# Load order of the head, merge weights multiplied inside the scan, and new turns of TensorE and GpSimd in a two-layer Mamba kernel

**Profiler page.** How to read it: one execution, slowest core, us unless ns; L and a number is a source line. 1 busy time by engine, 2 the same in 40 slices (tenths; PEclk the granted TensorE clock), 3 DMA queues, 4 the chain that set the end, 5 groups by cost and what they waited for, 6 DMA issues and landing times.

```text
span 3082.1 us, 42458 instructions; the slowest of 8 cores (3032.1 to 3082.1 us)
## 1 busy us (share of the span) xinstructions
PE 2389.0 (78%) x13184; PEld 1680.4 (55%) x13184; DVE 2654.5 (86%) x2393; ACT 2364.2 (77%) x3849; POOL 2391.4 (78%) x1158
## 2 busy tenths in 40 slices
PE   4977787888787887888878777878877799873279
PEld 1545665666666666566666565655666322431269
DVE  3857999999999999999999999999999654699634
ACT  1447999899999999999998998999988333388512
POOL 1318999999999999999999999999999553401340
PEclk6889999999999999999999999999999655775579
DMA  5151111212211112111111121111112772346430
GB/s 136 61 142 44 46 46 45 56 35 61 57 35 56 50 40 56 50 47 56 46 45 56 35 59 54 41 56 46 35 46 60 184 173 58 131 171 234 159 86 10
DMA packets 89471, 224.03 MB, mean 73 GB/s; under 512 B 14324, under 2 KB 20190, under 8 KB 88319
## 3 DMA queue, kind: packets, MB, share of 16 engines
q1 hardware_dynamic: 85024, 208.34, 23.5%
q0 software_dynamic: 4224, 12.98, 1.5%
HBM read 144.56 MB, written 76.71 MB: 72 GB/s over the span
## 4 chain that ended last, share of the span: by engine, by line
POOL 39%; DVE 23%; issue 15%; PE 14%; ACT 2%; another core or an unknown queue 2%; DMA 2%; SPq 2%; DVEq 1%; POOLq 0%; ACTq 0%
POOL arena L715 35%; DVE arena L1157 15%; PE bank L1488 3%; PE bank L1489 3%; DVE arena L1127 3%; PE bank L1566 3%; POOL arena L696 3%; DVE arena L1244 2%; ACT arena L998 1%; PE bank L1532 1%; SPq L520 1%; POOL carry L701 1%; DMA arena<-in_win 1%; DVE arena L1223 1%
## 5 line engine op out<-in xcount | busy, mean ns | idle before, releaser
L1157 DVE TENSOR_TENSOR_SCAN arena<-bank,carry,arena 128x512 f32<-128x512 f32 x1728 | 2045.6, 1260 | 59.5 <-ACT bank L895 58.6
L715 POOL TENSOR_TENSOR arena<-arena 128x1536 f32<-128x1536 f32 x576 | 1976.5, 3456 | 0.0
L1437 PE MATMUL bank<-cst,arena 128*128 128x128 f32 x10368 | 1288.6, 281 | 353.9 <-DVE arena L1157 340.3
L1437 PEld LDWEIGHTS bank<-cst,arena 128*128 128x128 f32 x10368 | 1186.9, 145 | 672.9 <-DVE arena L1157 536.9
L895 ACT ACTIVATE bank<-arena,aneg 128x512 f32<-128x512 f32 x1728 | 1193.3, 691 | 106.8 <-DVE arena L1157 104.1
L905 ACT ACTIVATE arena<-bank,cct 128x384 f32<-128x384 f32 x1152 | 651.5, 566 | 67.7 <-PE bank L1437 66.7
L1432 PE MATMUL bank<-arena,cst 128*128 128x512 f32 x648 | 343.0, 613 | 5.0 <-ACT arena L877 4.8
L696 POOL TENSOR_TENSOR arena<-arena 128x512 f32<-128x512 f32 x108 | 138.4, 1281 | 57.2 <-DVE arena L1145 57.2
L1244 DVE TENSOR_TENSOR_SCAN arena<-arena 128x768 f32<-128x768 f32 x88 | 155.3, 1807 | 5.6 <-ACT arena L998 2.9
L1532 PE MATMUL bank<-arena 96*128 96x384 f32 x288 | 130.7, 617 | 33.2 <-DVE arena L1227 31.5
L1566 PE MATMUL bank<-y,w 128*128 128x384 f32 x576 | 112.4, 347 | 34.0 <-issue 34.0
(11 more groups left out here) (133 smaller groups left out, 1935.0 us busy)
## 6 DMA issues: line engine op xcount, KB each, us to landing
arena<-bc_d SPq DMA_DIRECT2D x144, 512.0 KB, 4.7
h_d<-arena SPq DMA_DIRECT2D x96, 384.0 KB, 2.4
arena<-u_d SPq DMA_DIRECT2D x54, 256.0 KB, 3.9
arena<-u_d SPq DMA_DIRECT2D x54, 128.0 KB, 4.1
z_d<-arena SPq DMA_DIRECT2D x18, 256.0 KB, 2.3
u_d<-arena SPq DMA_DIRECT2D x4, 1152.0 KB, 6.5
yf_d<-arena SPq DMA_DIRECT2D x18, 256.0 KB, 4.0
yb_d<-arena SPq DMA_DIRECT2D x18, 256.0 KB, 4.0
```

The costliest lines, as they stand in the source:

```text
L715: pool.tensor_tensor(dbu[:, g % DBU_RING, ks, :], du[:, c % 2, ks, :], b, ALU.mult).then_inc(dBu_ready, 1)
L1157: dve.tensor_tensor_scan(h[:, g % H_RING, k, :], DA[k % 2][:, :], dbu[:, g % DBU_RING, k, :], carry[:, n, k:k + 1], ALU.mult, ALU.add).the ...
L1437: return pe.matmul(to, of, ident, start=first, stop=True, is_transpose=True, skip_group_check=True)
```

**Starting point.**

| what | value |
|---|---|
| median of 3 runs | 3092.23 us (3085.75 to 3100.26) |
| the profiled execution, time / span | 3083.91 us / 3082.1 us |
| spans of the cores | 3032.1 to 3037.5 us (die 0), 3071.2 to 3082.1 us (die 1) |
| busy share of the span | DVE 86%, POOL 78%, PE 78%, ACT 77%, weight loads 55% |
| busy from 1000 to 2000 us (inside the scan) | POOL 99.0%, DVE 97.2%, ACT 92.4%, PE 80.5% |
| chain that ended last | POOL 39%, DVE 23%, issue 15%, PE 14% |

**Computes.**

```python
# x: (2, 96, 96, 96); layer 0, a selective scan (L = 9216 positions, 768 channels, 16 states)
x1 = x + L0(gn(x))
#   xx, z = split(gn(x) @ W_in); xc = silu(depthwise_conv3x3(xx))
#   xl = [xc, xc, reversed xc, reversed xc]
#   x_dbl = xl @ W_x;  delta = softplus(x_dbl[:6] @ W_delta + b_delta);  B, C = the rest of x_dbl
#   h[n] = exp(delta * A[n]) * h[n] + delta * xl * B[n];   y = sum_n C[n] * h[n] + D * xl
#   L0 = (layernorm(sum of the four ways) * silu(z)) @ W_out
# layer 1, four directions of an S6 scan, merged
out = x1 + L1(gn(x1))
#   y_k = (C * h_k) @ yw.T + yb;  y_cat = [y_1 .. y_4]
#   L1 = ((y_cat @ mw.T + mb) * sigmoid(y_cat @ gw.T + gb)) @ ow.T + ob
```

**Modification.** In the head, the image comes first, in six pieces; the constants come on ScalarE's queue. The taps arrive as one row and TensorE spreads them over the partitions, by a product with a column of ones. The normalised image is written half by VectorE, half by ScalarE, and the ten projections of the tap sums stand before z. The merge product leaves the head: its eight parts and four biases are made one per chunk in chunks 1 to 12 of the scan ("folds"). In TensorE's turns, the three products of xdbl are spread over two steps, and the additions of softplus parts stand behind the third and fourth turn. GpSimd makes du for two channel groups at once and keeps the carries of two states at once.

```diff
-SC_RING = 12
+SC_RING = 8
+IMAGE_PIECES = 6
+FOLD_STEP = N - 1
         # folded(c): c in 1..12 -> (direction, part 0 or 1, or 2 for the bias)
         @block.sync
-            sp.dma_start(ybt[:, :], yb).then_inc(merge_parts_in[0], 16)
-            sp.dma_start(p_yw, yw.rearrange("(k p) m -> p k m", p=128)).then_inc(merge_parts_in[0], 16)
-            for half, arrived in enumerate(merge_parts_in):
-                part = wt[half * 2 * LAT:(half + 1) * 2 * LAT, :]
-                sp.dma_start(p_wt[:, 4 * half:4 * half + 4, :], part.rearrange("(k p) m -> p k m", p=128)).then_inc(arrived, 16)
-            for half, arrived in enumerate(image_in):
-                at = bass.ds(half * L // 2, L // 2)
+            for i, arrived in enumerate(image_in):
+                at = bass.ds(i * L // IMAGE_PIECES, L // IMAGE_PIECES)
                 sp.dma_start(xr[:, at], x[0, :, at]).then_inc(arrived, 16)
+            sp.wait_ge(pads_zeroed, 1)
+            sp.dma_start(p_xp[C:C + 1, :, :], inner.rearrange("o (h w) -> o h w", w=PW)).then_inc(edge_in, 16)
...
-            sp.dma_start(p_wa, wdw[:, 0:128].unsqueeze(0).broadcast_to([C + 1, 9, 128])).then_inc(conv_weights_in, 16)
-            sp.dma_start(p_wi, win[:, 0:D]).then_inc(conv_weights_in, 16)
...
         @block.gpsimd
-            def times_u(m, i):
+            def times_u(m, pair):
+                ks = slice(2 * pair, 2 * pair + 2)
...
-                pool.tensor_tensor(du[:, m % 2, i, :], dt[:, m % 2, i, :], u_of(m, i), ALU.mult).then_inc(du_ready, 1)
+                pool.tensor_tensor(du[:, m % 2, ks, :], dt[:, m % 2, ks, :], u_of(m, pair), ALU.mult).then_inc(du_ready, 2)
             def keep_carry(g):
...
-                pool.tensor_copy(carry[:, g % N, :], h[:, g % H_RING, :, T - 1]).then_inc(carry_kept, 1)
+                pool.tensor_copy(carry[:, n - 1:n + 1, :], last).then_inc(carry_kept, 2)
             for step in STEPS:
-                if is_state(step - 1):
+                if is_state(step - 1) and step % 2 == 0:
                     keep_carry(step - 1)
...
         @block.scalar
+            for to, of in ((cst[:, :], const), (vec[:, :], v192), (wz[:, :], win[0:C, D:2 * D]), (aneg[:, :], alog)):
+                act.dma_start(to, of).then_inc(norm_weights_in, 16)
+            act.dma_start(p_wi, win[:, 0:D]).then_inc(conv_weights_in, 16)
+            act.dma_start(taps[:, :, :], wdv).then_inc(conv_weights_in, 16)
+            act.dma_start(tap_row, wdw[:, 0:128].unsqueeze(0)).then_inc(conv_weights_in, 16)
...
+            act.activation(p_xp[0:C, HH + 1:H + 1, 1:W + 1], xr[:, HH * W:L].rearrange("c (h w) -> c h w", w=W), ACT.Identity,
+                           scale=gn[:, 3:4], bias=gn[:, 4:5]).then_inc(padded_ready, 1)
...
             def log_of_sum(m, i):
-                act.activation(ll[:, i % 2, :], ee[:, i % 2, :], ACT.Ln, bias=one).then_inc(ln_done, 1)
+                act.wait_ge(one_plus_exp, KT * m + i + 1)
+                act.activation(ll[:, i % 2, :], ww[:, i % 2, :], ACT.Ln, scale=-1.0).then_inc(ln_done, 1)
+            def copy_fold(c):      # at step 15, behind the fourth block
...
+                    act.copy(f_out, MIX[:, :]).then_inc(merge_weight_copied, 1)
         @block.vector
+            dve.tensor_scalar(p_xp[0:C, 1:HH + 1, 1:W + 1], xr[:, 0:HH * W].rearrange("c (h w) -> c h w", w=W), gn[:, 3:4],
+                              gn[:, 4:5], ALU.mult, ALU.add).then_inc(padded_ready, 1)
...
-                    wait(dve, carry_kept, g - H_RING + 1)
+                    wait(dve, carry_kept, (g - H_RING) // 2 * 2 + 2)
         @block.tensor
+            spread_taps()
+            pe.wait_ge(edge_in, 16)
+            pe.wait_ge(padded_ready, 2)
+            for i in range(XB):
+                project(i)
+            for c in range(Z_EARLY):
+                project_z(c)
+            for i in range(XB, 2 * XB):
+                project(i)
...
             for g in STEPS:
-                if is_state(g - 1):
-                    turn_h(g - 1, 0)
-                    turn_h(g - 1, 1)
-                if made := piece(g, LOG_AT):
-                    add_to_delta(*made, abs_done, ab)
-                if made := piece(g, FINISH_AT):
-                    add_to_delta(*made, ln_done, ll)
                 for b in range(TB):
-                    if b >= 2 and is_state(g - 1):
+                    if is_state(g - 1):
                         turn_h(g - 1, b)
-                    if is_state(g - 2):
-                        add_block(g - 2, b)
+                    if b == 2 and g % N == FOLD_STEP and folded(g // N):
+                        finish_fold(g // N)
+                    if b == 2 and (made := piece(g, FINISH_AT)):
+                        add_to_delta(*made, ln_done, ll)
+                    if b == 3 and (made := piece(g, LOG_AT)):
+                        add_to_delta(*made, abs_done, ab)
+                    if b == 2 and (made := piece(g - 1, XDBL_AT)):
+                        add_to_xdbl(made[0])
+                    if b == 3 and (made := piece(g - 1, XDBL_AT)):
+                        finish_xdbl(made[0])
+                    if b >= 1 and is_state(g - 2):
+                        add_block(g - 2, b - 1)
+                if is_state(g - 2):
+                    add_block(g - 2, TB - 1)
                 if made := piece(g, LOG_AT):
                     add_to_delta(*made, exp_neg_done, ee)
                 if made := piece(g, XDBL_AT):
-                    xdbl(made[0])
+                    start_xdbl(made[0])
...
+                if g % N == FOLD_STEP - 1 and folded(g // N):
+                    start_fold(g // N)
```

More of the change, by code:

```diff
@@ L166, in vmamba_then_s6 @@
         obt = sb("obt", [C, 1])
+        f_yw = sb("f_yw", [128, 2, LAT])
+        one_row = sb("one_row", [1, 128])
+        bsum = sb("bsum", [128, NDIR, 4])
         arena = sb("arena", [128, ARENA])
@@ L199, in vmamba_then_s6 @@
         p_z = p_z.rearrange("p (q j t) -> p q j t", q=2, j=2)
[L202 to L207, removed]
+        tap_row = p_z[0:1].rearrange("p q j t -> p (q j t)")[:, 0:9 * 128].rearrange("p (t d) -> p t d", t=9)
         step = 6 * PW + 4
-        at_rows = ARENA - 8 * 512 - 1904
+        at_rows = 42000
         at_taps = at_rows + 4 * step
@@ L281, in vmamba_then_s6 @@
         ZP = (bank[4:6], bank[6:8])
+        TAP_GROUPS, TAP_BANKS = ((0, 4), (4, 8), (8, 9)), (bank[0], bank[1], bank[5])
         phase_done = sem("phase_done")
         weights_in = sem("weights_in")
-        merge_parts_in = [sem(f"merge_parts_in_{half}") for half in range(2)]
+        yw_in = sem("yw_in")
+        merge_part_in = sem("merge_part_in")
+        merge_bias_copied = sem("merge_bias_copied")
         norm_weights_in = sem("norm_weights_in")
-        image_in = [sem(f"image_in_{half}") for half in range(2)]
+        image_in = [sem(f"image_in_{i}") for i in range(IMAGE_PIECES)]
         merge_weight_psum = sem("merge_weight_psum")
         merge_weight_copied = sem("merge_weight_copied")
-        merge_bias_step = sem("merge_bias_step")
         merge_bias_psum = sem("merge_bias_psum")
@@ L311, in vmamba_then_s6 @@
         conv_weights_ready = sem("conv_weights_ready")
+        taps_spread = sem("taps_spread")
+        row_set = sem("row_set")
         pads_zeroed = sem("pads_zeroed")
@@ L478, in vmamba_then_s6, with folded @@
         post = [*range(1, NCH - 1), 0, NCH - 1]
+        def folded(c):
+            return divmod(c - 1, NPASS + 1) if 1 <= c <= NDIR * (NPASS + 1) else None
         def in_slot(c):
@@ L510, in _ @@
                 (b1t[:, :], b1), (bmt[:, :], bm), (owt[:, :, :], ow.rearrange("(k p) c -> p k c", p=128)),
-                (obt[:, :], ob), (taps[:, :, :], wdv), (picked[:, :], pick),
+                (obt[:, :], ob), (ybt[:, :], yb), (picked[:, :], pick),
             ]
@@ L601, in spread_b, with load_merge_part, store_merge_part @@
                     .then_inc(B_spread[pair % 2], 16)
+            def load_merge_part(d):
+                part = wt[d * LAT:(d + 1) * LAT, :].rearrange("(k p) m -> p k m", p=128)
+                wait(sp, merge_bias_copied, d)
+                sp.dma_start(f_wt, part).then_inc(merge_part_in, 16)
+            def store_merge_part(d, ct):
+                sp.wait_ge(merge_weight_copied, NPASS * d + ct + 1)
+                sp.dma_start(mf_d[:, (2 * d + ct) * 2 * LAT:(2 * d + ct + 1) * 2 * LAT], f_out).then_inc(merge_weight_stored, 16)
             load_u(0)
@@ L608, in _ @@
                     spread_b(c, p)
+                    if p == 2 and folded(c) and folded(c)[1] == 0:
+                        load_merge_part(folded(c)[0])
+                    if p == 2 and folded(c - 1) and folded(c - 1)[1] < NPASS:
+                        store_merge_part(*folded(c - 1))
                     if p == 0 and c + 2 < NCH:
@@ L679, in _ @@
         def _(pool):
+            pool.memset(one_row[:, :], 1.0).then_inc(row_set, 1)
             pool.memset(p_xp, 0.0).then_inc(pads_zeroed, 1)
@@ L721, in _ @@
```

(123 more changed lines are left out.)

37 lines of the change are left out of this document (16 added, 21 removed).

**Predicted.** The prediction took TensorE's convolution branch to bound the head and a full GpSimd, with DVE close behind, the scan; 3092 - 32 (head) - 33 (scan) + 3 (folds) = 3030 us, between 2994 and 3064.

**Outcome.** Run time went down by 2.7%.

| what | before | after |
|---|---|---|
| median | 3088.99 us (4 runs) | 3007.25 us (4 runs, 3002.72 to 3012.06) |
| ratio, 95% interval | | 0.9734 (0.9708 to 0.976) |
| spans of the cores, die 0 / die 1 | 3032 to 3038 / 3071 to 3082 us | 2994 to 3007 / 2952 to 2959 us |
| first projection of the head | 76.91 us | 37.93 us |
| last convolution output of the head | 197.3 us | 159.4 us |

The kernel is 81.7 us faster by the medians. The first scan starts 36.0 us earlier (250.8 - 214.8), and the scan is 44.0 us shorter. (The scan's last start before is at 2400.2 us, not near 2350 us.) The traced cores are the slowest ones, core 5 before and core 1 after. Before, die 1 was the slower die, and after, die 0; the medians of the slower die, 3079.9 and 2997.7 us, and of the faster one, 3036.1 and 2955.0 us, differ by 82.2 and 81.1 us.

A forecast was written before the change was run, and what follows sets the result against it.

The forecast's parts named there:

- Head: the start: Head: image first, 4.6 KB instead of 437 KB of taps, no merge product; projections start near 38 us, not 77 us.
- Head: the end: Head: TensorE's split convolution, 94.6 us unchanged, starts near 70 us, ends near 165 us and sets the gain: 32 us.
- GpSimd is full: Scan: du by pairs saves GpSimd 0.56 us per chunk, carries by pairs 2.1 us: 48 us in 288 states.
- two thirds of that pass: Scan: DVE is close behind GpSimd, so 33 us pass; xdbl split and later softplus parts shorten DVE's wait.
- VectorE's idle time of 28 us per 1000: Scan: DVE's idle time, nearly all on ScalarE's decays, means GpSimd's gain can't pass whole.
- Scan: the sizes: Scan: 33 us gained; twelve folds cost ScalarE copies of 0.6 us and some TensorE time, mostly in slack: 3 us back.
- Tail: After the scan: unchanged, no term in the sum.
- The other side: Scan: folds and reordered turns delay decays, DVE stalls 6 us per chunk, 108 us against 65, near 3135 us; slower 0.03.

**Why the prediction was right, and where it was wrong.**

The kernel before took 3089 us and the changed one 3007 us, 82 us less; 3030 us was forecast, 62 us less, between 2994 and 3064. The direction and both places of the gain were right. The main cause of the gain in the scan was not the one that carried its term, so that this term came near the measured one is luck.

**Head: the start.** It was forecast that the projections start near 38 us instead of 77 us, since the weights of the convolution came last. They started at 37.93 us. What held them most was one transfer: with the taps brought into 97 partitions again, and the image still first, the start was 58.78 us and the kernel 3027 us. With the same bytes cut into 96 rows and one row it was 38.14 us and 3005.9 us. So it was not the 437 KB that had to go, as the forecast had it, but the shape. Of the 39 us, 21 were the 97-row transfer of the taps, and 18 everything else in the head together. A part of these 18 was not in the forecast. The timeline of the kernel before shows what stood in front of 76.91 us:

```profile
41.59 22.03 SPq L522 DMA_DIRECT2D arena<-in_win  x1
70.42 1.36 DVE L1096 TENSOR_TENSOR arena<-arena 97x1152 f32<-97x1152 f32 x1 [31.94 <-DMA arena<-in_win]
71.70 5.07 DVE L1100 TENSOR_SCALAR arena<-arena,gn 96x9216 f32<-96x9216 f32 x1
```

Of the 28.8 us that were read as the transfer of the projection weights (72.8 KB), 22.03 us were its issue, while the taps moved. And VectorE wrote the whole normalised image only behind the weights: from their landing at 70.42 us to the projections it took 6.5 us. The changed kernel writes that image ahead of the weights' wait, half by ScalarE; with the 97-row taps put back, the projections started as soon as the taps had landed (58.78 us).

**Head: the end.** It was forecast that TensorE's branch starts near 70 us, takes 94.6 us and sets a gain of 32 us. TensorE went on to z and the convolution at 65.4 us and the last output came at 159.4 us, 94.0 us later: the length held, the start was 4.6 us early. The branch ended 37.9 us earlier than before, of which 36.0 us reached the first scan. The term was 4 us too small.

**Scan: this is the step that failed.** It was forecast that "GpSimd is full", that work by pairs (du for two channel groups, carries of two states at once) saves it 48 us, and that two thirds of that pass, with the split of xdbl (three products on TensorE per chunk) as a help. With the pairs alone, the kernel before took 3091.9 us, a ratio of 1.0003: nothing passed. With the xdbl products put back into one block in the changed kernel, it took 3054 us, 47 us more, and the scan 2153.9 us instead of 2105.4 us on the die that sets the time (2139 to 2141 us on the other). The main cause is the block: 16 times in 18 chunks TensorE waited 2.8 us for ScalarE's reversal and then made three products at once; the next state was turned late, ScalarE stood before its scaling (60.9 us in all, 1.6 us after the change), and VectorE waited about 3 us for the decay behind it, 58.6 us in all. These waits went, 45.6 us of them net, and the scan lost 44.0 us. GpSimd comes second: with its pairs undone and the block gone, the kernel took 3033.6 us and the scan 2132.3 us, so 17 of the 44 us come without the pairs and the other 27 us only with them. These numbers fit two waits that stand side by side in each chunk, of which the longer one counts. The split and the pairs alone, in the kernel before, gave a scan of 2103.1 us, all of the gain.

Two readings led astray. GpSimd's busy time of 99% was taken for a full engine, and its records sum to 121.1 us per chunk (32 x 3.451 + 6 x 1.276 + 16 x 0.191), more than the chunk's 119.4 us (2149.4 / 18); records that overlap can't be added up to a capacity. And VectorE's idle time of 28 us per 1000 was seen, with its releaser, but used as the limit of what GpSimd could give, though it was itself the sum to be won: nearly all of it stood at one step of each chunk, and a timeline of two chunks shows that.

**Scan: the sizes.** 33 us less 3 us for the folds were forecast, 44.0 us came. The folds (the twelve parts of the merge product made inside the scan) were small, as forecast: the scan with the two edits alone and no folds took 2103.1 us, against 2103.2 to 2105.7 us on the cores of the changed kernel. But that holds only with TensorE's new order of turns and softplus additions; with the old order put back beside the folds, the kernel took 3021.6 us, 14 us more. Whether the folds or the smaller ring of scaled blocks (8 instead of 12) make that order needed stays open.

**Tail.** Forecast unchanged: 681.9 us from the last scan before, 686.3 us after, on the slowest core of each.

**The other side.** The risk named was that folds and new turns delay the decays by some 6 us per chunk. It did not happen: VectorE's scans waited 13.0 us in the whole scan after.

**What to carry to other kernels.**

Where two engines are both above 95%, look where the bottleneck's idle time stands before you price busy time: if it comes once per round at one step, look for one block in one engine's program order that makes it. Here the gain on the slower die needed that block split, while savings on the other engine were worth nothing until then. Once it is gone, price the next wait anew; the gains of two edits are then not those of each alone (in the scan here: 0 us for the pairs alone, 17 us for all but the pairs, 44 us together). For loads at the head, look at how a transfer moves, not only at where it stands in the queue: here a plateau of some 20 GB/s with nearly all DMA engines idle went away with another shape of the same bytes. And look at what an engine does between the landing and the waiting work: here 6.5 us.

**What the runs showed of the hardware.**

One transfer of 437 KB into 97 partitions moved at 20 to 22 GB/s once it was alone, and the same bytes as 96 rows and one row left no such plateau; the first scan started 14 to 22 us earlier by core, and the kernel took 3005.9 us, against 3027.05 us (on two chips). The windows view during the plateau, with the mean busy share of the 16 DMA engines and the GB/s at the end of the line, first of the kernel with the 97-row taps put back, then of the kernel before:

```profile
41.00:57.00 16.00, 0.00 (x0) 0.00 (x0) 0.00 (x0) 0.00 (x0) 0.00 (x0) 1.00 0.07 21
50.00:60.00 10.00, 0.34 (x1) 0.00 (x0) 0.00 (x0) 0.00 (x0) 0.00 (x0) 0.50 0.07 20
```

One engine of 16 busy all the time would give 0.06.

The Trainium skill, "DMA: Bandwidth & Descriptors", section "Why a DMA increments its semaphore by 16 and not by 1", says that a transfer is spread over the largest number of DMA engines, at most 16, that divides its slowest dimension, so that 96 partitions go to 16 engines and 127 to one. By that rule 97 rows, a prime number, are moved by one engine; the trace agrees with its busy share of 0.07, and the 96-row run in its effect, while no view here names the engine.

The merge phase at the end took about 43 us longer on one die than on the other, in both kernels, and not on the same die. The windows view gives the length, the busy time of TensorE, its weight loads, VectorE, ScalarE and GpSimd, then the mean granted clock, DMA share and GB/s. Core 0 of the kernel before:

```profile
2895.00:3033.00 138.00, 133.92 (x734) 128.97 (x732) 65.96 (x116) 36.35 (x63) 63.13 (x61) 0.99 0.31 88
```

Core 5 of the same execution:

```profile
2895.00:3033.00 138.00, 97.57 (x485) 89.87 (x484) 48.07 (x86) 26.79 (x47) 59.75 (x61) 0.81 0.30 84
```

At a mean granted clock of 0.99 core 0 was through with its matmuls in 138 us; core 5, at 0.81, had made two thirds (485 of 734 records), with TensorE busy for only 97.57 us; whether the lower clock or the longer waits came first, no run here shows. In the kernel after it is core 1 that has 0.80 and core 5 that has 0.99. Since it costs the same in both (the dies' spans differ by 43.8 us before and 42.7 us after), it takes no part in the difference. Which die it hits goes with the chip and not with the kernel: in the further runs, on three chips, the kernel before and every variant on the same chip had the same slower die, die 0 on two of the chips and die 1 on the third. So the traces before and after are probably of two chips. Why a chip has one slow die stays open.
